# An expert stage of a fused transformer kernel: down products turned so that features are rows, router weights spread over the partitions and multiplied in before them

## The chip, the cores and the metric

One core of a Trainium2 chip runs the whole program. The metric is the time of one execution on the device in microseconds; the kernel before has a median of 548.14 us over three runs (546.66 to 549.98).

## What is computed

Two layers act on 64 sequences of 32 tokens with 128 features: pooling, attention, a context mixer and a quantised feed-forward layer, then a second layer of subject weights, attention, category weights and a mixture of experts. The change is in the last stage, whose reference is (E = 6 experts, top 2 of them, 2 shared experts, C = 2 layers that share the expert weights):

```python
for j in range(C):
    residual = xf
    gate = (xf @ router_W[j] + router_b[j]) / TEMP
    biased = gate + gate_bias[j]
    _, ids = jax.lax.top_k(biased, TOPK)
    sel = (ids[:, :, None] == jnp.arange(E)[None, None, :]).any(axis=1)
    weights = jax.nn.softmax(jnp.where(sel, gate, -jnp.inf), axis=-1)
    h = jnp.einsum('nh,ehi->eni', xf, exp_Wup) + exp_bup[:, None, :]
    h = jax.nn.silu(jnp.einsum('eni,eij->enj', h, exp_Wg) + exp_bg[:, None, :]) * h
    eo = jnp.einsum('eni,eih->enh', h, exp_Wdown) + exp_bdown[:, None, :]
    combined = jnp.einsum('ne,enh->nh', weights, eo)
    s = (xf @ share_Wup + share_bup).reshape(-1, NS, I)
    s = jax.nn.silu(s @ share_Wg + share_bg) * s
    share_out = (s @ share_Wdown + share_bdown).sum(axis=1)
    y = residual + combined + share_out
    y = y * jax.lax.rsqrt(jnp.mean(y * y, axis=-1, keepdims=True) + EPS) * norm_w[j]
    xf = y
```

## The kernel before

The five engines run one instruction list each, written out by hand, and meet only through semaphores. The 2048 tokens are four chunks of 512; the expert stage (`moe_pe`, `moe_act`, `moe_pool`, `moe_dve`) runs over eight chunks, four for each of the two layers (`NCH`), and for each chunk over eight units (two shared experts, six routed ones), so 64 units.

A unit starts with features as rows, 128 x 512. `up_gate` makes six products of 512 columns in f32r, a one-pass form of float32: each of the up and the gate product is high times high, high times low part of x, and low part of the weight times high (L1374 to L1376). ScalarE makes the SiLU of the gate (L1451), and VectorE adds the up bias and multiplies, which gives the hidden values `HH` (L1559). `down` then turns the layout: the hidden values are the loaded operand, and four plain float32 products of 128 columns, two instructions each (L1391), give the output with tokens as rows. So the router's weight of a token is a scalar per partition, and `combine` multiplies and adds each routed expert in four VectorE instructions of 128 columns into `ACC` (L1579); the shared ones sum in bank 6. TensorE runs `up_gate(u + 1)` ahead of `down(u)`, and beside a chunk's units it transposes the router weights (L1423), adds the down biases (L1431), makes the router logits (L1359) and transposes back the chunk before (L1401). After a chunk VectorE adds ACC and bank 6 (`total`, L1589), GpSimd squares (L1488), VectorE sums the squares (L1593, L1594), GpSimd takes the power -0.5 (L1490), and VectorE scales (`norm`, L1603) and finishes (L1610, L1615). GpSimd also splits x for the second layer (L1480, L1482). The router's choice is in VectorE instructions between the units (`choose`, L1521 to L1536), its exponential on ScalarE (L1456), its weights L1546 to L1548. The output is stored chunk by chunk (L1718).

Ahead of the stage `own_pe`, `own_act` and `own_dve` apply the category weights (L1284, L1290, L1298, L1309).

## Time and profile before

| | |
|---|---|
| median of three runs | 548.14 us |
| the profiled execution: its time | 546.99 us |
| its span, first to last instruction | 545.1 us |
| what lies around the span | 1.9 us |
| TensorE matmul busy | 421.3 us, 77% |
| VectorE, ScalarE, GpSimd busy | 384.4, 241.4, 172.8 us |
| mean granted TensorE clock | 0.882 of full |
| expert stage on TensorE | 361.9 to 535.4 us |

The page of the profile gives busy times and the costliest groups; the groups by line with their shapes apart give the mean of one instruction; the timeline gives the order of the instructions and the waits between them. The expert stage is the last of the program, so what it gains or loses is read in its own stretch, from about 358 us to the end. Busy times of matmuls overlap their neighbours, since they are pipelined: what one costs in a stream is the distance from the start of one weight load to the next.

### The profile page before, as it was taken

How to read it: one execution, taken by the hardware profiler on the slowest of the kernel's cores; microseconds unless marked ns; L12 is line 12 of the kernel's file. 1: busy time of each engine (PE TensorE's matmuls, PEld its weight loads, DVE VectorE, ACT ScalarE, POOL GpSimd, SP SyncE). 2: the span in 40 equal slices, each digit the busy share in tenths (PEclk: the TensorE clock that was granted, in tenths of full speed). 3: DMA queues.
4: the chain of work that ended last, by engine and by line, in shares of the span. 5: the costliest groups of instructions: out<-in, count | busy, mean ns of one | idle time of the engine just before them, and what ended most of it. 6: DMA issues, size and time to landing. Idle time of an engine off the chain costs nothing. (4 is left out here: it accounts for less than half of the span.)

```text
span 545.1 us, 9780 instructions
## 1 busy us (share of the span) xinstructions
PE 421.3 (77%) x3470; PEld 326.7 (60%) x3470; DVE 384.4 (71%) x694; ACT 241.4 (44%) x427; POOL 172.8 (32%) x138
## 2 busy tenths in 40 slices
PE   1669786799997594053797885199999999999993
PEld 0157664567776342052376674188888888887882
DVE  6736899776365775977726887039877888879775
ACT  1229787262133359946049992035223242224220
POOL 6753554229595100003314663040112111201011
PEclk9869798699798798555989996689999999999997
DMA  8200000000000111111102222100000000000000
GB/s 332 119 1 1 2 1 1 2 1 2 1 1 0 45 43 43 43 47 45 45 25 58 61 60 62 53 1 1 1 1 1 2 1 1 2 19 1 21 20 19
DMA packets 20635, 16.17 MB, mean 30 GB/s; under 512 B 2288, under 2 KB 19056, under 8 KB 20208
## 3 DMA queue, kind: packets, MB, share of 16 engines
q1 hardware_dynamic: 20592, 15.59, 8.8%
q8 instruction: 28, 0.46, 0.4%
q14 instruction: 15, 0.12, 0.1%
HBM read 14.53 MB, written 1.05 MB: 29 GB/s over the span
## 5 line engine op out<-in xcount | busy, mean ns | idle before, releaser
L1451 ACT ACTIVATE arena<-PS,small 128x512 f32<-128x512 f32 x64 | 44.0, 688 | 115.4 <-PE PS L1376 115.4
L1391 PE MATMUL PS<-t_moe,arena 128*128 128x128 f32 x512 | 69.3, 278 | 1.3 <-DVE arena L1559 1.2
L1391 PEld LDWEIGHTS PS<-t_moe,arena 128*128 128x128 f32 x512 | 64.4, 191 | 8.4 <-DVE arena L1559 4.7
L1559 DVE SCALAR_TENSOR_TENSOR arena<-PS,t_moe,arena 128x512 f32<-128x512 f32 x64 | 48.0, 750 | 25.1 <-issue 19.1
L1579 DVE SCALAR_TENSOR_TENSOR arena<-PS,arena 128x128 f32<-128x128 f32 x192 | 53.7, 343 | 3.8 <-PE PS L1391 3.7
L1374 PE MATMUL PS<-mod_high,powers 128*128 128x512 f32 x128 | 55.6, 434 | 0.0
L1376 PE MATMUL PS<-mod_high,powers 128*128 128x512 f32 x128 | 50.3, 393 | 0.0
L1375 PE MATMUL PS<-mod_low,powers 128*128 128x512 f32 x128 | 50.1, 392 | 0.0
L411 PE MATMUL PS<-arena 128*128 128x128 f32 x256 | 36.0, 286 | 9.2 <-POOL arena L511 9.2
L511 POOL TENSOR_TENSOR arena<-arena,t_const 128x1024 f32<-128x1024 f32 x16 | 30.8, 1925 | 37.9 <-ACT arena L462 37.9
L1488 POOL TENSOR_TENSOR arena<-arena 128x512 f32<-128x512 f32 x8 | 8.3, 1041 | 108.4 <-DVE arena L1589 108.4
L411 PEld LDWEIGHTS PS<-arena 128*128 128x128 f32 x256 | 34.9, 200 | 13.0 <-ACT arena L465 7.5
L521 POOL TENSOR_TENSOR arena<-arena,small 128x1024 f32<-128x1024 f32 x16 | 30.6, 1915 | 34.4 <-DVE small L544 34.4
L915 POOL TENSOR_TENSOR arena<-arena 128x960 f32<-128x960 f32 (+14 forms) x30 | 37.1, 1235 | 8.6 <-DVE arena L977 5.3
L533 DVE TENSOR_REDUCE small<-PS 128x32 f32<-128x1024 f32 x16 | 19.5, 1218 | 26.9 <-PE PS L411 26.8
L977 DVE TENSOR_TENSOR arena<-PS,arena 128x1024 f32<-128x1024 f32 (+15 forms) x32 | 22.7, 723 | 20.6 <-PE PS L659 11.4
L499 ACT ACTIVATE arena<-PS 32x128 f32<-32x128 f32 x128 | 34.3, 268 | 5.1 <-PE PS L394 3.5
L465 ACT ACTIVATE arena<-PS,small 128x256 f32<-128x256 f32 x64 | 30.8, 568 | 0.0
L1376 PEld LDWEIGHTS PS<-mod_high,powers 128*128 128x128 f32 x128 | 24.0, 188 | 5.4
L1375 PEld LDWEIGHTS PS<-mod_low,powers 128*128 128x128 f32 x128 | 24.3, 190 | 2.9
L1374 PEld LDWEIGHTS PS<-mod_high,powers 128*128 128x128 f32 x128 | 24.3, 190 | 2.8
L425 PE MATMUL PS<-arena 128*32 128x32 f32 x1024 | 14.4, 218 | 14.6 <-DVE X L555 11.3
(292 smaller groups left out, 915.6 us busy)
## 6 DMA issues: line engine op xcount, KB each, us to landing
chosen<-w_subject SPq DMA_DIRECT2D x64, 64.0 KB, 1.7
chosen<-w_category SPq DMA_DIRECT2D x64, 64.0 KB, 1.8
t_moe<-moe_w SPq DMA_DIRECT2D x1, 1625.5 KB, 13.4
X<-x_fm SPq DMA_DIRECT2D x1, 1024.0 KB, 7.1
chosen<-x_tm SPq DMA_DIRECT2D x1, 1024.0 KB, 9.3
out<-arena SPq DMA_DIRECT2D x4, 256.0 KB, 2.3
t_attn<-attn SPq DMA_DIRECT2D x2, 321.5 KB, 9.9
t_ffn<-ffn_w SPq DMA_DIRECT2D x1, 576.0 KB, 11.1
```

Source lines behind the costliest of these rows:

```text
L411: ins = pe.matmul(score_bank(j, n)[:, b * P:(b + 1) * P], Q2[j % 2][:, r], K2[j % 2][:, r], start=False, stop=b == 3)
L465: ins = act.activation(qv(Q2[j % 2])[:, :, g, :], q, ACT.Identity, bias=qbiases[i][:, g:g + 1], scale=qscales[i][:, g:g + 1])
L499: ins = act.activation(dst[32 * g:32 * g + 32, :, q, :, g, :], v[32 * q:32 * q + 32, :, g, :, :], ACT.Copy)
L511: pool.tensor_tensor(qv(K2[j % 2]), over(KRAW[j % 2].rearrange("p (b s) -> p b s", b=PB), 2, HG), over(over(K["hmask"], 1, PB), 3, S), ALU ...
L915: pool.tensor_tensor(o, o, PP[k % 4][:, 0:2 * BPC * valid].rearrange("p (b s) -> p b s", s=valid), ALU.add)\
L1374: pe.matmul(to, piece(high, k), xh, start=True, stop=False)
L1375: pe.matmul(to, piece(high, k), xl, start=False, stop=False)
L1376: pe.matmul(to, piece(low, k), xh, start=False, stop=True).then_inc(done, 1)
L1391: ins = pe.matmul(to[:, t * P:(t + 1) * P], HH[u % 3][:, t * P:(t + 1) * P], w, start=k >= 2 or (k == 0 and t == 0), stop=k >= 2, skip_gro ...
L1451: act.activation(SB[u % 3], bank(2 + u % 2), ACT.Silu, bias=gbias[:, k:k + 1]).then_inc(mo["s"], 1)
L1559: dve.scalar_tensor_tensor(HH[u % 3], bank(u % 2), bias, SB[u % 3], ALU.add, ALU.mult).then_inc(mo["hh"], 1)
L1579: ins = dve.scalar_tensor_tensor(ACC[:, r], bank(4 + v % 2)[:, r], WX[:, at_w:at_w + 1], base[:, r], ALU.mult, ALU.add)
```

## The change

1. `down` keeps features as rows. The down weights are the loaded operand, split into high and low (`DN_HIGH`, `DN_LOW`), the hidden values are split into `HI` (ScalarE copy) and `LO` (VectorE subtraction), and a unit's down is three f32r products of 512 columns that sum in one bank for the whole chunk. The two shared experts' hidden values are added on GpSimd first and take one down.
2. The router weights are multiplied in before the down products: GpSimd multiplies the SiLU output by rows `WB`. For that ScalarE copies the transposed weights out of PSUM, SyncE writes them to a row of HBM and loads that row back to all 128 partitions, three experts at a time. VectorE's four instructions per routed unit go.
3. Squares are summed over features by TensorE against ones, the power -0.5 goes out to HBM and comes back as a row for all partitions, and the norm and the residual are instructions of 512 columns. The transposes back go; the output is stored with features as rows and turned on the host.
4. The units go by pairs of chunks, four shared ones and then six of each chunk; `up_gate` runs three units ahead, with three up banks. Router groups are pairs of chunks, the first one's logits and choice lie in the category stage; of the second layer's, the logits come from y before its norm, with the squares.
5. The down weights are split on GpSimd ahead of its part of the second attention.

```diff
+        def down_weights_pool(pool):
+            pool.wait_ge(ff["down_ps"], CH)
+            pool.tensor_copy(DN_HIGH[:, 0:E * P], MW["Wdn"])
+            pool.tensor_copy(DN_HIGH[:, E * P:7 * P], MW["Sdn"]).then_inc(mo["fused"], 1)
...
+                if s is l2 and c == 2:
+                    logit_dve(dve, 0)
+                    choose_dve(dve, 0, 0)
+                if s is l2 and c == 3:
+                    choose_dve(dve, 0, 1)
+                    choose_dve(dve, 0, 2)
...
+        PAIRED = 2 * UN
+        GROUPS = [range(n, n + 2) for n in range(0, NCH, 2)]
+        AHEAD = 3
...
             def up_gate(u):
...
+                if u >= 3:
+                    pe.wait_ge(mo["hh"], u - 2)
                 if u >= 2:
-                    pe.wait_ge(mo["hh"], u - 1)
+                    pe.wait_ge(mo["s"], u - 1)
...
             def down(u):
+                n, k = unit(u)
+                if k == 0:
+                    return
+                if k == 1:
+                    pe.wait_ge(mo["low_shared"], n + 1)
...
+                    pe.wait_ge(mo["low"], expert_number(u) + 1)
+                d = hiddens(u)
+                w = 6 if k == 1 else k - 2
+                to = bank(5 + n % 2)
+                pe.matmul(to, piece(DN_HIGH, w), HI[d % 3], start=k == 1, stop=False, skip_group_check=True)
+                pe.matmul(to, piece(DN_HIGH, w), LO[d % 3], start=False, stop=False, skip_group_check=True)
+                pe.matmul(to, piece(DN_LOW, w), HI[d % 3], start=False, stop=k == UN - 1, skip_group_check=True)\
...
+            def squares(n):
+                pe.wait_ge(mo["sq"], n + 1)
+                for t in range(TPC):
+                    ins = pe.matmul(bank(7)[:, 2 * t:2 * t + 2], YSQ[:, t * P:(t + 1) * P], K["ones"][:, 0:2],
+                                    start=True, stop=True)
                 if n < CH:
+                    for t in range(TPC):
+                        ins = pe.matmul(bank(7)[:, 8 + 8 * t:8 + 8 * t + E], Y[n % 2][:, t * P:(t + 1) * P], RW1,
...
+            for u in range(ALL + AHEAD + 1):
+                if u + AHEAD < ALL:
+                    up_gate(u + AHEAD)
...
+                if u < ALL:
+                    biases(u)
+                    down(u)
...
+            def high(u):
...
+                act.activation(HI[d % 3], HH[u % 3], ACT.Copy).then_inc(mo["high"], 1)
...
+            weigh(0)
+            for v in range(ALL + 1):
+                if v < ALL:
+                    gated(v)
+                if v:
+                    high(v - 1)
...
+            def weighted(u):
+                n, k = unit(u)
+                e = k - 2
+                pool.wait_ge(mo["s"], u + 1)
+                pool.wait_ge((first_rows if e < 3 else last_rows)[n % 2], 16 * (n // 2 + 1))
+                pool.tensor_tensor(SB[u % 3], SB[u % 3], WB[n % 2][:, e * CT:(e + 1) * CT], ALU.mult).then_inc(mo["sw"], 1)
+            def add_shared(u):
...
+                pool.tensor_tensor(HH[u % 3], HH[u % 3], HH[(u - 1) % 3], ALU.add).then_inc(mo["pair"], 1)
+            def low_shared(u):
...
+                pool.tensor_tensor(LO[d % 3], HH[u % 3], HI[d % 3].bitcast(f32), ALU.subtract).then_inc(mo["low_shared"], 1)
...
+            def low(u):
...
+                dve.wait_ge(mo["high"], d + 1)
+                dve.tensor_tensor(LO[d % 3], HH[u % 3], HI[d % 3].bitcast(f32), ALU.subtract).then_inc(mo["low"], 1)
...
+            for v in range(ALL + AHEAD + 9):
+                if 0 < v <= ALL:
+                    low(v - 1)
+                if v < ALL:
+                    hidden(v)
+                for n in after(v, AHEAD):
+                    total(n)
...
+            def weight_rows(n):
+                sp.wait_ge(mo["wT"], n + 1)
+                row_written(sp.dma_start(w_rows[n, :].rearrange("(e t) -> e t", e=E), chunk(HOT, n % CH)[0:E, :]))
+                if n >= 2:
+                    sp.wait_ge(mo["sw"], E * (n - 1))
+                cut = E // 2 * CT
+                sp.dma_start(WB[n % 2][:, 0:cut], w_rows[n, 0:cut].partition_broadcast(P)).then_inc(first_rows[n % 2], 16)
+                sp.dma_start(WB[n % 2][:, cut:], w_rows[n, cut:].partition_broadcast(P)).then_inc(last_rows[n % 2], 16)
+            def rstd_row(n):
...
+                row_written(sp.dma_start(r_rows[n, :].rearrange("(p t) -> p t", t=TPC), rstd[n % 2]))
...
+                sp.dma_start(RB[n % 2], r_rows[n, :].partition_broadcast(P)).then_inc(row_in[n % 2], 16)
```

`row_written` lets SyncE wait until the row is in HBM. Each engine's list works on its step v or u; the routed units of a pair of chunks are the steps 4 to 15 of its sixteen.

## Rows read from the trace of the kernel before

**Rows 1.** The page, its first part: busy time and share of each engine.
```profile
PE 421.3 (77%) x3470; PEld 326.7 (60%) x3470; DVE 384.4 (71%) x694; ACT 241.4 (44%) x427; POOL 172.8 (32%) x138
```

**Rows 2.** Groups by line, shapes apart, 365 us to the end: busy us, mean ns | idle before.
```profile
L1391 PE MATMUL PS<-t_moe,arena 128*128 128x128 f32 x512 | 69.3, 278 | 1.3 <-DVE arena L1559 1.2
...
L1579 DVE SCALAR_TENSOR_TENSOR arena<-PS,arena 128x128 f32<-128x128 f32 x192 | 53.7, 343 | 3.8 <-PE PS L1391 3.7
...
L1559 DVE SCALAR_TENSOR_TENSOR arena<-PS,t_moe,arena 128x512 f32<-128x512 f32 x64 | 48.0, 750 | 25.1 <-issue 19.1 <-ACT arena L1451 5.7
L1451 ACT ACTIVATE arena<-PS,small 128x512 f32<-128x512 f32 x64 | 44.0, 688 | 115.4 <-PE PS L1376 115.4
```

**Rows 3.** Timeline of TensorE's weight loads, one unit: start us, length us, instructions.
```profile
369.75 0.19 PEld L1374 LDWEIGHTS PS<-mod_high,powers 128*128 128x128 f32 x1
...
370.44 1.09 PEld L1391 LDWEIGHTS PS<-t_moe,arena 128*128 128x128 f32 x8
...
371.45 0.19 PEld L1374 LDWEIGHTS PS<-mod_high,powers 128*128 128x128 f32 x1
```

**Rows 4.** Timeline, the stage's first weight load and the combine behind its last down.
```profile
361.93 0.19 PEld L1374 LDWEIGHTS PS<-mod_high,powers 128*128 128x128 f32 x1
...
535.38 1.13 DVE L1579 SCALAR_TENSOR_TENSOR arena<-PS,arena 128x128 f32<-128x128 f32 x4 [0.50 <-PE PS L1391]
```

**Rows 5.** Timeline, the weight loads of sixteen logit products.
```profile
363.20 3.77 PEld L1359 LDWEIGHTS PS<-t_moe,H 128*128 128x128 f32 x32
```

**Rows 6.** Groups by line from 365 us: transposed weights, eight chunks; bias products, four chunks.
```profile
L1423 PE MATMUL PS<-t_const,arena 128*8 128x128 f32 x32 | 4.8, 272 | 0.0
...
L1431 PE MATMUL PS<-t_moe,arena 8*128 8x128 f32 x32 | 4.6, 283 | 0.0
```

**Rows 7.** Timeline: a VectorE subtraction, a ScalarE copy, and a hand-off between the two.
```profile
249.39 0.84 ACT L1684 ACTIVATE powers<-t_moe 128x768 fp32r<-128x768 f32 x1
...
359.03 0.69 DVE L1498 TENSOR_TENSOR mod_low<-H,mod_high 128x512 fp32r<-128x512 f32 x1
...
364.97 0.69 ACT L1451 ACTIVATE arena<-PS,small 128x512 f32<-128x512 f32 x1
...
365.76 0.75 DVE L1559 SCALAR_TENSOR_TENSOR arena<-PS,t_moe,arena 128x512 f32<-128x512 f32 x1 [2.83 <-ACT arena L1451]
```

**Rows 8.** Groups by line from 365 us: GpSimd's two operations, and ScalarE's table loads.
```profile
L1488 POOL TENSOR_TENSOR arena<-arena 128x512 f32<-128x512 f32 x8 | 8.3, 1041 | 108.4 <-DVE arena L1589 108.4
L1490 POOL TENSOR_TENSOR arena<-arena 128x4 f32<-128x4 f32 x8 | 8.1, 1008 | 15.8 <-DVE arena L1594 15.8
...
L1456 ACT ACT_TABLE_LOAD x3 | 3.8, 1283 | 0.1
```

**Rows 9.** Timeline, VectorE beside GpSimd: once one operand from SBUF, once two.
```profile
442.81 1.28 POOL L1482 TENSOR_TENSOR mod_low<-arena,mod_high 128x512 fp32r<-128x512 f32 x1
442.94 1.12 DVE L1579 SCALAR_TENSOR_TENSOR arena<-PS,arena 128x128 f32<-128x128 f32 x4
...
453.40 1.04 POOL L1488 TENSOR_TENSOR arena<-arena 128x512 f32<-128x512 f32 x1 [9.30 <-DVE arena L1589]
...
453.70 0.80 DVE L1548 TENSOR_TENSOR arena<-arena 128x48 f32<-128x48 f32 x1
```

**Rows 10.** Groups by line from 365 us: the same VectorE line, twice the columns.
```profile
L1548 DVE TENSOR_TENSOR arena<-arena 128x96 f32<-128x96 f32 x1 | 0.3, 261 | 0.0
```

**Rows 11.** Timeline of the category stage: VectorE's bias addition of chunk 1.
```profile
359.86 0.69 DVE L1309 TENSOR_TENSOR H<-PS,arena 128x512 f32<-128x512 f32 x1
```

**Rows 12.** The page: GB/s in 40 slices, and issues with KB and us to landing.
```profile
GB/s 332 119 1 1 2 1 1 2 1 2 1 1 0 45 43 43 43 47 45 45 25 58 61 60 62 53 1 1 1 1 1 2 1 1 2 19 1 21 20 19
...
X<-x_fm SPq DMA_DIRECT2D x1, 1024.0 KB, 7.1
...
out<-arena SPq DMA_DIRECT2D x4, 256.0 KB, 2.3
```

**Rows 13.** Timeline, VectorE's last instruction; the span ends 2.8 us after it.
```profile
541.62 0.69 DVE L1615 TENSOR_TENSOR arena<-arena,PS 128x512 f32<-128x512 f32 x1
```

561 lines of the change are left out of this document (319 added, 242 removed).

## Prediction

> **What bounds the kernel now.** I read the page first, then the groups by line of the last stage, then its timeline. On the page TensorE is the busiest engine, and VectorE is close behind it [rows 1]; both are averages over seven stages, so only the stretch of the expert stage counts, 361.9 to 535.4 us, 173.5 us for 64 units, or 43.4 us for sixteen [rows 4]. In it the groups by line show that ScalarE waits 115.4 us for TensorE and that the down products wait for nobody (1.3 us in all); VectorE, with 53.7 us of combining and 48.0 us of hidden values, is second [rows 2]. The timeline shows TensorE's beat: three loads of 512-column products take 370.44 - 369.75 = 0.69 us, so 0.23 each, and the eight instructions of a down take 371.45 - 370.44 = 1.01 us [rows 3]. A unit is thus some 2.3 us, 37 of the 43.4 us; the rest are logits, transposes and bias products. TensorE bounds the stage, and the path to the end is its list.
>
> **TensorE's list after.** A down becomes three products of 512 columns, 0.69 us for 1.01, and 64 of them become 56, since the shared ones are paired: 64 x 1.01 = 64.6 us become 56 x 0.69 = 38.6, less 26 us. The back transposes go: 32, which I price as the others, 4.8 us for 32 [rows 6], less 4.8. Small products grow: sixteen logit products (two loads each) took 3.77 us, 0.118 a load [rows 5]; before there are 64 loads, 7.5 us. After there are 32 for layer 1 and, with the squares, eight a chunk and eight more for layer 2's logits in four chunks: 128, or 15.1 us, more by 7.6. Bias products keep their columns, 1.15 us a chunk, and weight transposes 0.6 [rows 6]. The list is shorter by 23 us. A full round of two chunks is 16 x 1.38 + 14 x 0.69 + 2.3 + 1.2 + 3.8 (two chunks' squares with logits) = 39.1 us, later ones 1.9 less: call it 38, for the 43.4 of before.
>
> **The new loop between VectorE and ScalarE.** This is where I think most of the gain is limited. VectorE's list is low(v-1), hidden(v), low(v), and low(v) needs ScalarE's copy of hidden(v). So no routed unit can be shorter than hidden, copy and low in a row: 0.75 [rows 2], a copy between SBUF and f32r that took 0.84 for 768 columns, so about 0.63 for 512, and 0.69 for the subtraction [rows 7]. Hand-offs: VectorE started 0.10 us after ScalarE's end (364.97 + 0.69 to 365.76) [rows 7]; two of them, 0.2. The loop is 2.07 + 0.2 = 2.27 us at the top and, where the overlap of neighbours hides part, 2.15 at the bottom; I take 2.25. TensorE needs 2.07 for the same unit, so it no longer leads there. VectorE's extra work (total, choice, norm) is put between hidden and low, where it would wait 0.8 us for the copy anyway, so much of it is hidden: total is free, the choice of a group (about 1.4, 1.8 and 1.2 us in three units) costs 0.6 + 1.0 + 0.4 = 2 us a round. ScalarE's exponential brings two table loads of 1.28 us [rows 8] and stands between two copies, where ScalarE has 2.25 - 0.69 - 0.63 = 0.9 us to spare: 2 x 1.28 + 0.24 - 0.9 = 1.9 us a round in three of four rounds. VectorE's four combines (53.7 us in all) go [rows 2], but they lay beside TensorE and bought no time before.
>
> GpSimd gets 48 products by the spread weights at 1.04 [rows 8], 50 us, and additions, shared low parts and squares: some 25 us in a round of 38, so it doesn't bound by its sum. Its order costs something at the change from shared to routed units: addition 1.04, weighted 1.04, hidden 0.75, hand-offs, 3.05 us from one hidden to the next, then 2.4. The four shared units take 5.1 us at TensorE's pace (up/gate 1.38, down 0.69, up/gate 1.38, SiLU, hidden). A round by this loop: 5.1 + 3.05 + 2.4 + 10 x 2.25 = 33.05, plus 2 and 1.9 of above and 0.8 for the second layer's norm: 37.7.
>
> **What GpSimd does to VectorE's instructions.** A VectorE subtraction with both operands in SBUF that met a running GpSimd one took 0.80 us and ended at 454.50, just after GpSimd's at 454.44 [rows 9]; the same line took 0.26 us for twice the columns where nothing ran beside it [rows 10]. An instruction with PSUM as one operand ran 1.12 us beside GpSimd, four times its 0.34 less overlap, undisturbed [rows 9]. Every low(v) has both operands in SBUF, and GpSimd now works 1.04 us of each 2.25. In the even beat they just miss: the gate's SiLU starts when ScalarE has copied, 0.69 us, and low runs in that same time, so the weighted product begins as low ends. Only GpSimd's extra work (squares, power, split: five or six a round, 0 to 0.7 us each) stands in low's way: 0 to 4 us a round, and I take 1.2. A round is then 38.9 us, and TensorE's 38 beside it makes the two nearly equal; I take 39.
>
> The Trainium skill has this as a rule: "SBUF — State Buffer", in "Who interferes with whom", says that a VectorE instruction with two SBUF inputs and a GpSimd instruction that reads SBUF exclude each other for their whole length. Rows 9 agree (0.80 us for 0.26). Taken for every unit it gives a time of its own, the second rival below.
>
> **Start of the stage.** In the category stage VectorE's addition of chunk 1 ends at 360.55 [rows 11]. Sixteen loads of logits follow (1.9 us by rows 5), so the last additions and the stage's first product come 2 us later, near 363.9. Then the choice of two chunks (about 4.3 us of small instructions, with an addition of 0.69 between) and the exponential: weights at 370.5. TensorE holds up_gate(2) for them; before it had them later, but waited for nothing. ScalarE must load the SiLU table (1.28), make two SiLUs and copy the weights: 372.9. SyncE's row: bounded by the 2.3 us of a 256 KB store above [rows 12] and, below, by nothing shorter in these rows; I take 1.9, so 374.8. The spread of three experts, 768 KB: at 332 GB/s of the first slice 2.4 us plus 1.8 to land, 4.2; from X's 1024 KB in 7.1 us about 7 [rows 12]; take 5.6. So the first weighted product starts at 380.4, hidden(4) ends at 382.3. TensorE has seven up/gates, one shared down and the second logits to do till then, so part of this wait is covered; without that cover it would all be lost.
>
> **The sum.** Hidden(4) at 382.3; to hidden(15) 11 x 2.25 + 0.8 for the shared low part + 2 + 1.9 = 29.5; to hidden(19) 5.1: 416.9. Two rounds of 39: 494.9. The last twelve: 3.05 + 2.4 + 22.5 + 2 for norms and GpSimd: 524.9. Copy, low and last down: 0.1 + 0.63 + 0.1 + 0.69 + 0.7 = 2.2: 527.1, for 535.3 of before. TensorE's list alone from the same point gives about 524.
>
> **The tail grows.** Before it takes 545.1 - 535.3 = 9.8 us. After: total 0.69, squares 1.04, TensorE's eight loads 0.95 and 0.45 to its result, scaling 0.2, power 1.01, row out 1.8, row spread over the partitions 2.3 (256 KB, like the store) [rows 12], norm 0.75, residual 0.69, hand-offs 0.4, and store and end 2.8 [rows 13]: 13.1. The span is 540.2 us, with 1.9 around it 542.1, 4.9 less than its own 546.99. The median of the runs lies 1.2 above that execution, which makes 543.3; I say 543.
>
> **Edits at nothing.** The split of the down weights on GpSimd (copy and subtraction of 896 columns, about 3.5 us) waits for the last feed-forward down; GpSimd has no attention work until the subject stage is over, some 10 us later. If that cover were gone it costs its 3.5 us. SyncE's broadcasts need 1.75 MB a chunk in about 19 us, 92 GB/s, which is under the 332 GB/s shown [rows 12]. SyncE holds rstd rows and weight rows in one list; each has six units or more, over 13 us, before it is needed. The norm's loads shrink by 127 KB behind other loads.
>
> **The rivals.**
> (a) Only TensorE counts: locks and extras fall into its gaps. Rounds of 38 and a last part by its list: 539 us. For it: the three units of lead, and three buffers of everything. Against: the loop has 2.25 for TensorE's 2.07.
> (b) Slower: low and weighted get out of step, and low waits for GpSimd in each unit, as in rows 9. The wait is up to 2.25 + x, where weighted ends when low should start; worked from 1.04 held in each beat it is 0.6 us in the worst case, 44 units: 26 us, 569 us; where it hits half of them, 556. It decides from 0.15 us a unit on (44 x 0.15 = 6.6 us eats the gain). For it: TensorE's bursts (squares, bias) shift the beat. Against: after a collision the order falls back into the even beat, as VectorE holds ScalarE's next SiLU back.
> (c) Hand-offs dearer than the 0.10 seen, since several semaphores stand before each instruction: 2.5 us a unit, 44 x 0.25 = 11 us, 554.
> (d) The spread rows come late: reading one row 128 times at 60 GB/s, the most that a middle slice shows [rows 12], would make a chunk 29 us: over 600. It decides under 92 GB/s.
> (e) The change doesn't shorten TensorE's downs (the three products don't run at 0.23): 56 x 0.3 = 17 us back, 555. The six products of the same form beside them speak against it.
>
> **Chances.** My forecast, 538 to 548, 0.42; (a) 0.24; (b) 0.17, (c) 0.10, (d) 0.04, (e) 0.03. What a measurement of this kernel can tell from no change is 0.5%, 2.7 us: faster is below 545.4, slower above 550.9. Faster: (a) 0.24 and 0.29 of the forecast's; same: 0.13 of it and 0.04 of (b) and (c); slower: 0.30. The range leaves out two in ten: (d), the heavy end of (b), and a little below (a): 533 to 562. The likeliest case's own range is 538 to 548.
>
> **What would show it.** In the profile after: down loads 0.23 us apart; from one low to the next 2.2 to 2.3 us with ScalarE's copy between; mean low 0.69 if they miss GpSimd, over 0.85 if (b); the idle of VectorE before low put down to ScalarE; first weighted product near 380 us with a wait for DMA; last down near 527, tail 13 us. Wrong if waits for the row loads recur in later chunks, if TensorE's granted clock falls below full after its waits at the start, or if GpSimd's product with spread rows takes more than 1.04.

## The result, and the profile after

The changed kernel takes 572.66 us (median of 4, 571.06 to 574.86) where the kernel before takes 548.66 in the same session (median of 4, 546.66 to 549.98): a ratio of 1.044, interval 1.0395 to 1.0492. The forecast was 543.0 with a range of 533 to 562. Sign and range are both missed. The profiled execution spans 571.0 us, 30.8 more than the 540.2 of the prediction's sum.

The page after: busy time of each engine, and two kinds of transfer issue with KB each and the us to landing (answering to [rows 1] and [rows 12]).

```profile
PE 418.3 (73%) x3110; PEld 305.0 (53%) x3110; DVE 373.0 (65%) x529; ACT 276.4 (48%) x492; POOL 255.8 (45%) x205
...
chosen<-w_rows SPq DMA_DIRECT2D x16, 768.0 KB, 5.2
...
chosen<-r_rows SPq DMA_DIRECT2D x8, 256.0 KB, 3.9
```

Against [rows 1] GpSimd is busy for 83 us more and ScalarE for 35, but both are still the least busy of the four; TensorE and VectorE have less to do than before. So the time is in waits between the engines. The groups by line from 345 us on, shapes apart, say which:

```profile
L1599 POOL TENSOR_TENSOR arena<-arena,chosen 128x512 f32<-128x512 f32 x48 | 59.7, 1245 | 46.6 <-ACT arena L1535 46.5
...
L1717 DVE SCALAR_TENSOR_TENSOR arena<-PS,t_moe,arena 128x512 f32<-128x512 f32 x64 | 47.6, 745 | 31.3 <-POOL arena L1599 15.1 <-ACT arena L1535 12.2 <-PE PS L1453 3.5
L1724 DVE TENSOR_TENSOR splits<-arena,splits 128x512 fp32r<-128x512 f32 x48 | 46.7, 974 | 26.1 <-ACT splits L1548 25.4
...
L1548 ACT ACTIVATE splits<-arena 128x512 fp32r<-128x512 f32 x56 | 35.2, 629 | 56.9 <-DVE arena L1717 53.3 <-POOL arena L1604 3.5
L1470 PE MATMUL PS<-splits,down_high 128*128 128x512 f32 x56 | 26.0, 464 | 7.8 <-DVE splits L1724 7.8
```

L1599 is the product by the spread weights, L1717 hidden, L1724 the routed low part, L1548 the copy to f32r, L1470 the first down product. The low part takes 974 ns on average, with 693 as its median, and L1599 1245 with a median of 1094: both have a tail of long instances. TensorE, which waited for nobody at its down products in [rows 2] (1.3 us), now waits 7.8 us for low.

Where the 30.8 us lie, from the starts of hidden in the timeline (384.02 for unit 4, 422.98 for 19, 470.44 for 35, 518.16 for 51, 550.80 for 63), each ending 0.75 later (units are numbered from 0, and a round is the sixteen units of a pair of chunks):

| stretch | predicted | measured | off by |
|---|---|---|---|
| end of hidden(4) | 382.3 | 384.8 | +2.5 |
| to the end of hidden(19) | 34.6 | 39.0 | +4.4 |
| two rounds of sixteen units | 78.0 | 95.2 (47.5 and 47.7) | +17.2 |
| last twelve units | 30.0 | 32.6 | +2.6 |
| to the end of the last down | 2.2 | 3.1 | +0.9 |
| tail | 13.1 | 16.4 | +3.3 |

The differences add up to the 30.8 us, but for rounding.

The rounds carry it. Within a round most units are as fast as forecast or faster. This is the even beat in the timeline after (start us, length us, instruction, idle before):

```profile
400.12 1.09 POOL L1599 TENSOR_TENSOR arena<-arena,chosen 128x512 f32<-128x512 f32 x1 [1.03 <-ACT arena L1535]
...
401.61 0.69 DVE L1724 TENSOR_TENSOR splits<-arena,splits 128x512 fp32r<-128x512 f32 x1 [0.70 <-ACT splits L1548]
402.22 0.74 DVE L1717 SCALAR_TENSOR_TENSOR arena<-PS,t_moe,arena 128x512 f32<-128x512 f32 x1
402.24 1.10 POOL L1599 TENSOR_TENSOR arena<-arena,chosen 128x512 f32<-128x512 f32 x1 [1.03 <-ACT arena L1535]
403.00 0.63 ACT L1548 ACTIVATE splits<-arena 128x512 fp32r<-128x512 f32 x1 [0.84 <-DVE arena L1717]
403.67 0.69 DVE L1724 TENSOR_TENSOR splits<-arena,splits 128x512 fp32r<-128x512 f32 x1 [0.70 <-ACT splits L1548]
```

Low and GpSimd's product just miss each other, low takes 0.69 and a unit 2.05 us (401.61 to 403.67), as the prediction has it (2.25). The round is lost in single units. Hidden(19) to hidden(35), interval by interval: 4.26, 3.34, 2.04, 4.50, 3.79, 3.85, 2.20, 4.40, 3.41, 2.93, 2.04, 2.05, 2.06, 0.76, 3.32, 2.51. What stands in six of the long ones, from the same timeline:

```profile
432.09 1.50 POOL L1633 TENSOR_TENSOR arena<-arena,small 128x4 f32<-128x4 f32 x1
...
434.24 1.29 POOL L1592 TENSOR_TENSOR mod_low<-arena,mod_high 128x512 fp32r<-128x512 f32 x1
434.58 1.50 DVE L1724 TENSOR_TENSOR splits<-arena,splits 128x512 fp32r<-128x512 f32 x1 [1.21 <-ACT splits L1548]
...
435.49 2.59 POOL L1599 TENSOR_TENSOR arena<-arena,chosen 128x512 f32<-128x512 f32 x2
...
437.12 0.75 DVE L1717 SCALAR_TENSOR_TENSOR arena<-PS,t_moe,arena 128x512 f32<-128x512 f32 x1 [1.04 <-POOL arena L1599]
...
439.19 1.25 POOL L1599 TENSOR_TENSOR arena<-arena,chosen 128x512 f32<-128x512 f32 x1 [1.11 <-ACT arena L1535]
439.52 1.47 DVE L1724 TENSOR_TENSOR splits<-arena,splits 128x512 fp32r<-128x512 f32 x1
...
442.98 1.09 POOL L1599 TENSOR_TENSOR arena<-arena,chosen 128x512 f32<-128x512 f32 x1 [2.54 <-ACT arena L1535]
443.03 1.08 DVE L1678 TENSOR_SCALAR arena<-arena 128x48 f32<-128x48 f32 x1
...
446.19 1.28 ACT L1552 ACT_TABLE_LOAD   x1
...
453.02 1.28 POOL L1592 TENSOR_TENSOR mod_low<-arena,mod_high 128x512 fp32r<-128x512 f32 x1
453.04 1.81 DVE L1724 TENSOR_TENSOR splits<-arena,splits 128x512 fp32r<-128x512 f32 x1
...
456.19 1.04 POOL L1626 TENSOR_TENSOR arena<-arena 128x512 f32<-128x512 f32 x1 [0.38 <-DVE arena L1731]
456.21 1.56 DVE L1724 TENSOR_TENSOR splits<-arena,splits 128x512 fp32r<-128x512 f32 x1
```

In the unit at 4.50 us, the longest of the round, GpSimd does the power (L1633), the rounding copy and the subtraction of the second layer's split (L1592) before the product by the weights, which starts at 435.49, 1.5 us after its SiLU has ended (434.03). In the units at 3.79 and 3.85 us the small instructions of the choice of experts push low back until GpSimd has started on the next product: low at 439.52 takes 1.47, which is the rest of GpSimd's 1.25 and its own 0.69. A 48-column instruction of the choice (L1678) takes 1.08, and ends 0.04 after the product beside it; another of its shape, L1681, takes 0.18 with nothing on GpSimd beside it. Two table loads are in the unit at 4.40; GpSimd's split (L1592) and squares (L1626) hold low in those at 3.41 and 2.93.

TensorE's granted clock also changed. Before it is 1.00 of full speed in every stretch from 365 to 535 us. After, it isn't in the rounds (window views: the stretch, then busy time of PE, PEld, DVE, ACT and POOL, the granted clock, the DMA share and GB/s; first the kernel before, then the changed one):

```profile
420.00:440.00 20.00, 20.00 (x133) 17.60 (x133) 15.03 (x40) 4.85 (x8) 3.81 (x4) 1.00 0.01 1
```

```profile
384.00:423.00 39.00, 36.27 (x162) 27.11 (x161) 26.42 (x48) 21.32 (x33) 18.00 (x16) 1.00 0.27 89
423.00:470.00 47.00, 40.96 (x182) 30.64 (x181) 33.23 (x53) 22.16 (x35) 28.45 (x24) 0.96 0.25 79
470.00:518.00 48.00, 43.37 (x177) 32.20 (x176) 32.76 (x52) 22.89 (x36) 27.63 (x24) 0.89 0.26 78
518.00:554.00 36.00, 31.51 (x131) 22.31 (x130) 24.95 (x32) 15.55 (x26) 21.19 (x18) 0.97 0.21 66
```

The lower level, 0.50 or 1.2 GHz, is granted around 429 to 432, 477 to 480 and 497 to 503 us, where the 512-column products stand 0.43 us apart instead of 0.23. TensorE had stood still for 0.69, 0.69 and 1.79 us shortly before; after waits of 1.45, 1.80 and 1.66 us in the first round it stayed at full speed. By the clock of the windows that is some 4 us of the first round and 11 of the second (an estimate), and yet the second is only 0.2 us longer.

The tail after, from the same timeline of the last 18 us:

```profile
554.01 0.63 PE L1472 MATMUL PS<-splits,down_low 128*128 128x512 f32 x1
...
556.63 1.84 PE L1494 MATMUL PS<-t_const,arena 128*128 128x2 f32 x8 [1.99 <-POOL arena L1626]
...
558.75 1.86 POOL L1633 TENSOR_TENSOR arena<-arena,small 128x4 f32<-128x4 f32 x1 [2.27 <-DVE arena L1742]
...
562.26 0.34 SPq L1882 DMA_DIRECT2D chosen<-r_rows  x1
...
566.22 1.13 DVE L1756 SCALAR_TENSOR_TENSOR arena<-arena,t_moe,chosen 128x512 f32<-128x512 f32 x1 [5.76 <-DMA chosen<-r_rows]
```

It is longer mainly by three terms: the squares' products 1.84 us, for the 1.4 priced, with the granted clock at its lower level, 1.2 GHz (0.50 in the window from 554 to 571, where TensorE had been stopping before it); GpSimd's power 1.86 for 1.01, beside a VectorE instruction of the other half of the norm; and the spread row 3.9 us for 2.3.

### The profile page after: what moved, and what is told of

Its sections match the earlier page's. It is cut to its first block, busy times and chain, and to the rows that moved or that the text cites. A ratio compares the mean times of both kernels' runs of the same rounds, so it can differ in the third digit from the quotient of the medians.

```text
span 571.0 us, 9094 instructions
## 1 busy us (share of the span) xinstructions
PE 418.3 (73%) x3110; PEld 305.0 (53%) x3110; DVE 373.0 (65%) x529; ACT 276.4 (48%) x492; POOL 255.8 (45%) x205
## 4 chain that ended last, share of the span: by engine, by line
PE 31%; SPq 22%; issue 19%; DVE 15%; POOL 7%; ACT 3%; DMA 2%; POOLq 0%; DVEq 0%; ACTq 0%
SPq L1852 5%; SPq L1851 5%; SPq L1857 5%; SPq L1858 5%; POOL arena L1599 4%; PE PS L1451 2%; PE PS L666 2%; PE PS L1296 2%; PE PS L1452 2%; PE PS L1453 2%; SPq L1850 2%; PE PS L718 1%; DVE arena L1717 1%; PE PS L422 1%; DVE small L552 1%
## 5 line engine op out<-in xcount | busy, mean ns | idle before, releaser
L1599 POOL TENSOR_TENSOR arena<-arena,chosen 128x512 f32<-128x512 f32 x48 | 59.7, 1245 | 46.6 <-ACT arena L1535 46.5
L1717 DVE SCALAR_TENSOR_TENSOR arena<-PS,t_moe,arena 128x512 f32<-128x512 f32 x64 | 47.6, 745 | 31.3 <-POOL arena L1599 15.1
L1724 DVE TENSOR_TENSOR splits<-arena,splits 128x512 fp32r<-128x512 f32 x48 | 46.7, 974 | 26.1 <-ACT splits L1548 25.4
L1548 ACT ACTIVATE splits<-arena 128x512 fp32r<-128x512 f32 x56 | 35.2, 629 | 56.9 <-DVE arena L1717 53.3
L1451 PE MATMUL PS<-mod_high,powers 128*128 128x512 f32 x128 | 52.9, 413 | 5.7 <-ACT arena L1535 5.7
L1452 PE MATMUL PS<-mod_low,powers 128*128 128x512 f32 x128 | 51.8, 405 | 0.0
L1453 PE MATMUL PS<-mod_high,powers 128*128 128x512 f32 x128 | 51.8, 404 | 0.0
L523 POOL TENSOR_TENSOR arena<-arena,t_const 128x1024 f32<-128x1024 f32 x16 | 30.8, 1925 | 33.1 <-ACT arena L473 33.1
L422 PE MATMUL PS<-arena 128*128 128x128 f32 x256 | 37.4, 293 | 9.1 <-POOL arena L523 9.1
L422 PEld LDWEIGHTS PS<-arena 128*128 128x128 f32 x256 | 36.4, 208 | 12.9 <-ACT arena L476 7.4
L1825 POOL TENSOR_TENSOR powers<-arena,powers 128x1024 fp32r<-128x1024 f32 x1 | 2.3, 2343 | 70.5 <-ACT small L1821 70.5
L1451 PEld LDWEIGHTS PS<-mod_high,powers 128*128 128x128 f32 x128 | 25.2, 196 | 14.1 <-issue 8.6
L1470 PE MATMUL PS<-splits,down_high 128*128 128x512 f32 x56 | 26.0, 464 | 7.8 <-DVE splits L1724 7.8
L476 ACT ACTIVATE arena<-PS,small 128x256 f32<-128x256 f32 x64 | 30.8, 567 | 0.0
L1453 PEld LDWEIGHTS PS<-mod_high,powers 128*128 128x128 f32 x128 | 25.2, 197 | 5.7
## 6 DMA issues: line engine op xcount, KB each, us to landing
t_moe<-moe_w SPq DMA_DIRECT2D x1, 1498.5 KB, 12.9
```

The source lines that it names most:

```text
L422: ins = pe.matmul(score_bank(j, n)[:, b * P:(b + 1) * P], Q2[j % 2][:, r], K2[j % 2][:, r], start=False, stop=b == 3)
L476: ins = act.activation(qv(Q2[j % 2])[:, :, g, :], q, ACT.Identity, bias=qbiases[i][:, g:g + 1], scale=qscales[i][:, g:g + 1])
L1451: pe.matmul(to, piece(high, k), xh, start=True, stop=False)
L1452: pe.matmul(to, piece(high, k), xl, start=False, stop=False)
L1453: pe.matmul(to, piece(low, k), xh, start=False, stop=True).then_inc(done, 1)
L1548: act.activation(HI[d % 3], HH[u % 3], ACT.Copy).then_inc(mo["high"], 1)
```

## The experiments

The theories to tell apart. The port: low and GpSimd's product exclude each other (the rival (b) on record), and that alone costs the time. The extras: the choice, the shared pair on GpSimd, the table loads and GpSimd's squares each make a unit long, port or no port. The lists: VectorE's and ScalarE's orders tie each low to the copy before it, and another order would open the loop. And TensorE's own list. Gains below are differences of ratios times 548 us. One difference carries about 3 us of uncertainty, since each interval is 0.3 to 0.5% to either side.

**GpSimd's product as a store only.** It writes 1024 zeros a partition and reads nothing; the multiplication by router weights is left out.

```
- pool.tensor_tensor(SB[u % 3], SB[u % 3], WB[n % 2][...], ALU.mult).then_inc(mo["sw"], 1)
+ if u > 4:
+     pool.wait_ge(mo["sw"], expert_number(u))
+ pool.memset(chosen[:, 14 * CT:16 * CT], 0.0).then_inc(mo["sw"], 1)
```

> GpSimd's weighted product (two SBUF reads, 1.09 us) becomes a memset of 1024 columns (about 0.87 us, no read), so the router weights are left out of the hidden values; every wait and its place stay. Theory A (the shared port is most of the loss): the 48 low subtractions fall from a mean of 0.97 to 0.69 us, a round from 47.6 to about 41, and the time from 572.7 to about 547. Theory B (the serial order hidden, copy, low on VectorE and ScalarE is most of it): low falls too, but the stops at the choice, at the table loads and after them stay, the round is 44 to 46, the time 559 to 566.

560.73 us, ratio 1.026 (1.0227 to 1.0291): 10 us of the 24. The groups by line from 345 us, then its timeline:

```profile
L1601 POOL MEMSET chosen<- 128x1024 f32 x48 | 45.8, 954 | 47.6 <-ACT arena L1535 46.7
...
L1726 DVE TENSOR_TENSOR splits<-arena,splits 128x512 fp32r<-128x512 f32 x48 | 38.1, 793 | 26.0 <-ACT splits L1548 25.3
```

```profile
434.32 0.95 POOL L1601 MEMSET chosen<- 128x1024 f32 x1 [1.04 <-ACT arena L1535]
434.52 0.69 DVE L1726 TENSOR_TENSOR splits<-arena,splits 128x512 fp32r<-128x512 f32 x1
```

Low starts in the middle of a running memset and takes its undisturbed 0.69. The unit at 3.79 becomes 2.86; the rounds fall from 47.5 and 47.7 to 45.0 and 43.8, not to 39.

Two things keep the 10 us from being a clean price. The small instruction of the choice is held even by the memset:

```profile
437.17 0.95 POOL L1601 MEMSET chosen<- 128x1024 f32 x1 [1.91 <-ACT arena L1535]
...
437.25 0.91 DVE L1680 TENSOR_SCALAR arena<-arena 128x48 f32<-128x48 f32 x1
```

And TensorE's clock is at its lower level for less of the second round than in the changed kernel: 1.00 from 470 to 518 us, for 0.89. Where the two traces have the same share of it, the store saves 1.5 us (from hidden(4) to hidden(19)), 2.4 (first round) and 3.0 (last twelve units); where the shares differ, in the second round, 4.0. So some 7 us are not the clock's.

**The same with GpSimd busy as long as before.** A memset of 128 columns goes ahead of the 1024, 205 + 955 ns by the profile, near the 1.09 to 1.10 of the product. The router weights are left out again.

```
+ pool.memset(wT[:, 7 * P:8 * P], 0.0)
  pool.memset(chosen[:, 14 * CT:16 * CT], 0.0).then_inc(mo["sw"], 1)
```

> As the first run with a memset, but with a second memset of 128 columns before it, so that GpSimd works as long as with the weighted product (1.05 to 1.1 us) and reads nothing (router weights left out). If the 12 us were the shared port, the time stays at 560 to 562; if they were the 0.14 us by which the memset was shorter, it goes back towards 567 or more.

561.72 us, 1.0255 (1.0211 to 1.0299), the same as the shorter one, and low again at 797 ns:

```profile
L1727 DVE TENSOR_TENSOR splits<-arena,splits 128x512 fp32r<-128x512 f32 x48 | 38.2, 797 | 28.2 <-ACT splits L1548 27.5
```

So the 10 us are not for the product being 0.15 us shorter; what is left is that it no longer reads SBUF.

**VectorE's order turned round**: hidden(v) ahead of low(v-1). Everything is computed.

```
+ if v < ALL:
+     hidden(v)
  if 0 < v <= ALL:
      low(v - 1)
- if v < ALL:
-     hidden(v)
```

> VectorE does hidden(v) before low(v-1) in place of after it, so ScalarE's copy of one unit runs beside VectorE's hidden of the next. Nothing is left out. Theory B: the loop of 2.05 us is gone, extra work on VectorE or ScalarE is absorbed by slack, a round goes from 47.6 to 40 to 42 us and the time to 545 to 552. Theory A: low still has two SBUF operands and now meets GpSimd's product more often, mean low 0.97 or more, round 45 or more, time 562 or more.

568.79 us, 1.0408 (1.0377 to 1.0439): 2 us, within the uncertainty.

**ScalarE a unit ahead**: SiLU of v+1 before the copy of v-1, with the kernel's order on VectorE, and with the one above.

```
- for v in range(ALL + 1):
+ for v in range(ALL + 2):
      if v < ALL:
          gated(v)
-     if v:
-         high(v - 1)
+     if v > 1:
+         high(v - 2)
```

> ScalarE's order alone (SiLU of v+1 before the copy of v-1), VectorE's list as it was. If ScalarE's order alone is the tight one, most of the gain of both together is here, 552 to 560; if both loops must be opened, it gains under 5 us (568 or more), as the swap alone did.

> Two orders are changed, nothing is left out: VectorE does hidden(v) before low(v-1), and ScalarE does the SiLU of unit v+1 before the copy of unit v-1, so neither engine holds the next unit's first step behind the last unit's second. Theory C (each engine's list is a loop of its own; the swap on VectorE alone gained only 4 us since ScalarE's SiLU still stands behind the copy, and GpSimd's product behind the SiLU): stops of one engine no longer add, a round goes from 47.6 to 41 to 43 us, time 545 to 555. Theory A (shared port): with GpSimd running ahead it meets low more often; round 46 or more, time 563 or more.

With both, 583.76 us, 1.065 (1.0594 to 1.0712); with ScalarE's alone 587.41, 1.072 (1.0682 to 1.0764). Both are slower than the changed kernel, by 11 and 15 us. The theory of the lists falls: opening the even loop this way gains nothing. The groups of the run with both orders turned:

```profile
L1548 ACT ACTIVATE splits<-arena 128x512 fp32r<-128x512 f32 x56 | 34.9, 622 | 1.7 <-DVE arena L1717 1.3
L1470 PE MATMUL PS<-splits,down_high 128*128 128x512 f32 x56 | 27.0, 483 | 24.9 <-DVE splits L1724 20.4 <-POOL splits L1609 4.5
```

ScalarE no longer waits for hidden at its copy (1.7 us, for 56.9), but each copy comes later, and with it low; TensorE waits 24.9 us at its downs where it waited 7.8. Here it counts how soon a unit's low is done, not how freely the engines run.

**Both orders with the store in place of the product.** The router weights are left out.

> Both orders opened as above, and the weighted product made a memset (router weights left out), so no GpSimd instruction of a routed unit reads SBUF. Against the run with both orders: theory A says the lock is then the larger part, 15 us or more between the two; theory C says 5 to 10 us, and the round comes down to TensorE's list of 38 to 40 us, time 535 to 545.

567.36 us, 1.0343 (1.0298 to 1.0389): 17 us under the same order with the product. The port may cost more where the path of a unit is longer; but the trace with the product has TensorE's clock at 0.93 and 0.96 in its rounds and this one at 1.00, so a part can be the clock's.

**The shared pair's addition and low part on VectorE**, in the kernel's order and with hidden ahead of low; everything is computed.

```
- elif k == 1:
-     add_shared(v)
- if 0 < v <= ALL and unit(v - 1)[1] == 1:
-     low_shared(v - 1)
...
+ if k == 1:
+     dve.wait_ge(mo["hh"], u + 1)
+     dve.tensor_tensor(HH[u % 3], HH[u % 3], HH[(u - 1) % 3], ALU.add).then_inc(mo["pair"], 1)
```

> The addition of the two shared hidden values and their low part go from GpSimd to VectorE; nothing is left out. If GpSimd's order (addition, weighted, low part, weighted) sets the change from shared to routed units, the 7.6 us from hidden(19) to hidden(21) become about 5 and the time falls by 8 to 10 us to about 563. If TensorE sets that stretch, since it comes late into the shared units, the time falls by 3 at most. A copy that VectorE waits for inside the shared units could cost 1 us a chunk: 575.

> VectorE's swapped order (alone 4 us) and the shared addition and low part on VectorE (alone 4 us) together, nothing left out. If the two act at different places, 564 to 566; if they share one slack, 568.

568.23 us, 1.0386 (1.036 to 1.0413), and 566.73, 1.0339 (1.0296 to 1.0381): 3 and 6 us, the first at the edge of what can be told. The change from shared to routed units falls from 7.6 to 6.1 us (2.99 and 3.09); the last two shared units take 4.38 and 1.44 in place of 3.32 and 2.51, the same together. In the trace of the second, TensorE's granted clock is 1.00 in the whole stage, and everything is computed: so the clock alone doesn't explain the 24 us, of which 18 are still there.

**No table loads**: a Copy in place of the exponential, so the router weights are wrong in size.

```
- act.activation(TA, TA, ACT.Exp)
+ act.activation(TA, TA, ACT.Copy)
```

> ScalarE's exponential of the router becomes a copy, so the two table loads of 1.28 us beside it go in all four groups (the exponential is left out of the weights). If they stand in the loop, hidden(26) to hidden(27) falls from 4.40 to about 2.1 us, three times, and one load goes ahead of the stage: 6 to 9 us less, 564 to 567. If the loop has slack there, under 2 us.

569.68 us, 1.0427 (1.0407 to 1.0448): 1 us, nothing that can be told. But the loads had cost what the rows say. In the first stretch the unit falls from 4.40 to 2.05 and hidden(4) to hidden(15) from 29.4 to 27.0. In the round after it the unit falls to 3.89 only, and TensorE's clock is 0.57 in the window from 449 to 453 us, after a wait of 3.48, where the changed kernel has 1.00; two later units, hidden(30) and hidden(32), then take 3.09 and 3.40 for 2.04 and 2.06. The lower clock comes at another place in this run, and with it goes the gain of the round.

**The choice's comparisons left out** for three of the four groups of chunks; their router weights are then not those of the two best.

```
+ if g and part < 2:
+     return
  if part == 0:
      dve.wait_ge(mo["logit"], g + 1)
```

> For the groups after the first the comparisons of the router's choice (nine small VectorE instructions, about 3 us a group) are left out, so their choice is the first group's. In the changed kernel hidden(23) to hidden(25) takes 3.79 and 3.85 us where the even beat has 2.05. If VectorE's list is a loop with no slack, these fall to about 2.1 each: 3 groups x 3.5 = 10 us less, 562. By the cover that the prediction counted (0.8 us a unit) it would be 2 us a round, 6 us: 567.

562.05 us, 1.0261 (1.0219 to 1.0304): 10 us, for 3.5 a group in the timeline. The units at 3.79 and 3.85 become 2.06 and 2.05.

**The squares and layer 2's copy on ScalarE**; everything is computed. For the squares:

```
- pool.tensor_tensor(YSQ, Y[n % 2], Y[n % 2], ALU.mult).then_inc(mo["sq"], 1)
+ act.activation(YSQ, Y[n % 2], ACT.Square).then_inc(mo["sq"], 1)
```

> Two things that stand in GpSimd's list before a weighted product go to ScalarE: the squares of a chunk (1.04 us) and the rounding copy of the second layer's x (0.6 us). Nothing is left out. If GpSimd's list is what holds hidden(20), (23), (28) and (29), 1 to 2 us each, the round falls by 2 to 3 us and the time by 6 to 10, to 563 to 567. ScalarE has 0.7 us of room a unit, so if its list is as tight, nothing is gained or 2 us lost.

567.09 us, 1.0334 (1.0282 to 1.0387): 6 us. The units at 4.26, 4.50 and 2.93 become 3.26, 2.77 and 2.04, so GpSimd's list is what held them: 3.6 us a round. A part is lost again at units 28, 30 and 32 (3.90, 3.05 and 3.39 for 3.41, 2.04 and 2.06), behind a stretch at the lower clock (0.57 from 446 to 454).

**The low part left out**, and the product on it: a down is two products and waits for ScalarE's copy.

```
- pe.wait_ge(mo["low"], expert_number(u) + 1)
+ pe.wait_ge(mo["high"], hiddens(u) + 1)
- pe.matmul(to, piece(DN_HIGH, w), LO[d % 3], start=False, stop=False, skip_group_check=True)
```

> The low part of the hidden values and its product are left out in all units (down is two products, and waits for ScalarE's copy), so the hidden values keep f32r's precision only. Theory D (the path of a unit from its up product to its down, 6.4 us, has under 2 us of slack in the 8.3 us that TensorE's lead of three units gives, and every extra beyond it stops TensorE): the path shortens by 0.7 to 1.8 us a unit, TensorE's list by 56 x 0.23 = 13 us, the round comes to 38 to 40 us and the time to 535 to 545. If GpSimd's and ScalarE's extras set the stops by themselves: 553 to 560.

551.94 us, 1.008 (1.0046 to 1.0115): 20 us, between the two ranges expected. It is still not faster than the kernel before, though low is gone and TensorE's list is 12.9 us shorter (56 x 0.23). Its groups show what then holds VectorE, GpSimd's product:

```profile
L1596 POOL TENSOR_TENSOR arena<-arena,chosen 128x512 f32<-128x512 f32 x48 | 52.7, 1103 | 48.3 <-ACT arena L1532 48.2
L1710 DVE SCALAR_TENSOR_TENSOR arena<-PS,t_moe,arena 128x512 f32<-128x512 f32 x64 | 48.0, 751 | 85.5 <-POOL arena L1596 54.3 <-ACT arena L1532 15.7 <-PE PS L1453 8.4
```

**Four at once**: the store in place of the product, the shared pair on VectorE, three groups' comparisons out, Copy for the exponential.

> Four single steps together: weighted product as a memset, comparisons of the choice and exponential left out after the first group, shared addition and low part on VectorE. The single gains were 12, 10.6, 3.0 and 4.4 us. If they are separate stops, they add to 30 us: 543. If they overlap (while one stops the pipeline another waits its turn anyway), 548 to 553, and what is left against TensorE's list of 38 us a round is GpSimd's squares, power and split.

545.43 us, 0.9956 (0.9929 to 0.9983), with rounds of 39.6 and 38.3. The single gains are 10 + 3 + 10 + 1 = 24, together they bring 27: within the uncertainty they add up. TensorE's granted clock is 1.00 through all of its rounds. With the four gone the kernel runs at the pace that the prediction gave it, which is luck in part: the 39 of the prediction held 3.9 us for a choice and tables that are gone here. Its groups:

```profile
L1717 DVE SCALAR_TENSOR_TENSOR arena<-PS,t_moe,arena 128x512 f32<-128x512 f32 x64 | 47.6, 746 | 5.7 <-POOL chosen L1601 2.6 <-ACT arena L1535 1.4 <-PE PS L1453 1.0
...
L1731 DVE TENSOR_TENSOR splits<-arena,splits 128x512 fp32r<-128x512 f32 x48 | 39.0, 812 | 25.8 <-ACT splits L1548 25.1
```

**The roles exchanged**: VectorE multiplies by the weights, GpSimd makes the routed low parts. Everything is computed.

```
- pool.tensor_tensor(SB[u % 3], SB[u % 3], WB[n % 2][...], ALU.mult).then_inc(mo["sw"], 1)
+ pool.tensor_tensor(LO[d % 3], HH[(v - 1) % 3], HI[d % 3].bitcast(f32), ALU.subtract).then_inc(mo["low"], 1)
...
+ dve.tensor_tensor(HH[u % 3], HH[u % 3], WB[n % 2][...], ALU.mult).then_inc(mo["sw"], 1)
```

> Nothing is left out: VectorE multiplies the hidden values by the spread weights itself (0.69 us), and GpSimd makes the low part of routed units (1.1 to 1.3 us) in its place. The path of a unit is as long as before, the two still read SBUF beside each other, but hidden no longer waits for GpSimd's list, where squares, power and split stand. If GpSimd's place in front of hidden is what costs, 555 to 562; if the whole length counts (theory D), no change: GpSimd's list now delays down instead, 568 to 578.

570.64 us, 1.0411 (1.0377 to 1.0445): no gain that can be told. The groups have nearly the same two lengths, on the other engines' lines:

```profile
L1621 POOL TENSOR_TENSOR splits<-arena,splits 128x512 fp32r<-128x512 f32 x48 | 60.0, 1257 | 56.4 <-ACT splits L1548 56.2
...
L1720 DVE TENSOR_TENSOR arena<-arena,chosen 128x512 f32<-128x512 f32 x48 | 48.3, 1006 | 1.7
```

**VectorE alone on the path.** VectorE multiplies hidden by the spread weights and writes the f32r operand of the down itself; it adds the shared pair as well. Copy, low part and the product on it are left out, so the hidden values enter the down at f32r's precision only. GpSimd keeps the squares, the power and the splits.

```
+ dve.tensor_tensor(HI[d % 3], HH[u % 3], WB[n % 2][...], ALU.mult).then_inc(mo["high"], 1)
- high(v - 1)
...
- weighted(v)
...
- low(v - 1)
```

> VectorE multiplies the hidden values by the spread weights (or adds the shared pair) and writes the down operand in f32r itself; ScalarE's copy, the low part and its product are left out, and GpSimd has only squares, power and split. The path from the up product to the down is SiLU 0.69, hidden 0.75, product 0.69 and hand-offs, 3.6 with the up/gate for 6.4; TensorE's list is 16 x 1.38 + 14 x 0.46 + 7 = 35.5 us a round. Theory D: TensorE is never stopped for long in a round, 36 to 38 us, time 520 to 532, so faster than both kernels. If the choice and the tables still stop it as now (3.5 and 1 us a round), 535 to 545.

536.08 us (535.49 to 537.23), 0.9794 (0.9771 to 0.9817): faster than both kernels, than the one before by 2.1%, if that precision is enough for the use. It isn't the 520 to 532 of the short path alone, but inside the range with the choice and the tables. Rounds take 38.4 and 37.5. A group and a window:

```profile
L1708 DVE TENSOR_TENSOR splits<-arena,chosen 128x512 fp32r<-128x512 f32 x48 | 36.5, 760 | 3.2 <-PE PS L1469 1.6
```

```profile
423.00:460.00 37.00, 34.33 (x164) 26.57 (x163) 29.93 (x53) 14.12 (x20) 7.46 (x8) 1.00 0.30 101
```

Against the window from 423 to 470 us of the changed kernel, GpSimd has 7.5 us in a round for 28.5, VectorE is 81% busy (29.93 of 37) for 71%, and the clock is 1.00 for 0.96.

**Its third product put back.** The high product of the down is summed twice, so the down is wrong in value; the list is that of the change again, on the short path.

```
+ pe.matmul(to, piece(DN_HIGH, w), HI[d % 3], start=False, stop=False, skip_group_check=True)
```

> The kernel with VectorE's weighting, with a third down product of 512 columns on the same operand put back (the high product is summed twice, so the down is off by that), 0.23 us a down. If the short path is what counts, TensorE's list alone grows: 14 x 0.23 = 3.2 us a round, 41 to 42, the time 546 to 549. If the short list was what made it fast, TensorE's stops return as well: a round of 44 or more, 558 or more.

545.44 us, 0.9945 (0.9916 to 0.9975): 8 us more than without it, where the list alone could give at most 12.9. The stops of the changed kernel don't come back, with rounds of 40.6 and 39.7. So of the 36 us between the change and the version above, some 8 are the product on TensorE. The other 27 are what this version took away besides: the shorter way from SiLU to down, the shared pair's work on GpSimd (3 us by itself), the meetings of low with GpSimd's product (up to 10 by themselves), and TensorE's time at the lower clock, which is 1.00 in its rounds too. How they divide was not tested.

## Why the prediction missed

The step that failed is the pricing of what stands between the even units, and the idea that it falls into gaps so that TensorE's list of 38 us nearly bounds a round. In the first round GpSimd's squares, power and split were priced at 1.2 us and take 4.7, the choice at 2 and takes 3.5, the change to routed units at 5.45 and takes 7.6, the shared units at 5.1 and take 8.65.

**TensorE's list: right.** Down products run 0.22 to 0.23 us apart (loads at 470.60, 470.82 and 471.05), and the four-at-once run reaches rounds of 38.3 and 39.6 where the list was priced at 38. What is wrong is that this is the bound. In the window from 423 to 470 us TensorE stands still for 6.0 us (40.96 busy of 47), where the window before (420 to 440) has no gap.

**The even beat: right in form, dear by a tenth.** 2.05 us measured for 2.25. That gave the sum 2 us a round in hand (luck), which hid part of the errors below.

**"The choice of a group costs 0.6 + 1.0 + 0.4 = 2 us a round": failed.** It is 3.5 (3.79 and 3.85 where 2.06 and 2.05 stand without it), 10 us in all. The step priced it as VectorE's time less the wait for the copy. With the store in place of the product the two units still take 2.86 and 3.68, 2.4 over the beat: 0.7 of it is the small instruction that the memset holds too (0.91 for 0.18), and the rest is the chain itself, beyond the cover. The other 1.1 is that a low which the choice has pushed back meets GpSimd's next product, and that wasn't priced.

**"In the even beat they just miss", "0 to 4 us a round, and I take 1.2": failed in size.** The even beat does miss, as argued. But units 23, 28 and 29, which carry GpSimd's extra work, take together 4.7 us more than three even ones, and with the squares and the copy on ScalarE the units at 4.50 and 2.93 fall to 2.77 and 2.04. The cost is not low's wait alone: the product itself starts late behind that work. And in the round from 423 to 470 us low met a GpSimd instruction in six units of twelve (the lows at 429.18, 434.58, 439.52, 450.34, 453.04 and 456.21 take 1.48, 1.50, 1.47, 1.10, 1.81 and 1.56 us), so 4.8 us a round over their 0.69. Over the stage low is longer by 48 x (974 - 693) = 13.5 us and the product by 48 x (1245 - 1094) = 7.2, and the runs without the reading give 10 us back. This is rival (b), given 0.17; the sign set for it, a mean low over 0.85, came with 0.974, and it accounts for 7 to 10 of the 24 us. Half of the units are hit, as in its case of 556 us; the 17 above that are the other terms, on which that sum rested too. "After a collision the order falls back into the even beat" held: 2.05 follows within a unit or two. The Trainium skill says in "SBUF — State Buffer", "Who interferes with whom", that a VectorE instruction with two SBUF inputs contends with a GpSimd instruction that reads SBUF and not with one that only writes it. The traces agree: low takes 1.47 us for 0.69 beside the product, and 0.69 beside the memset.

**"The four shared units take 5.1 us": failed.** 9.6 us in the first round, and 8.65 in the next. In the stretch 411 to 425 us TensorE has no gap: it works off squares, bias products and downs that had piled up, which the step had put elsewhere. With the four extras gone these units still take 8.6 us, TensorE busy throughout at a clock of 1.00, and 10.9 in the version with VectorE alone on the path. So this length is TensorE's list and no loss by itself; the loss is that TensorE stands still in the routed units, and can't catch up here. **The change to routed units**, priced 3.05 + 2.4 = 5.45, takes 7.6: addition and low part of the pair on GpSimd (1.29 and 1.09) stand ahead of the first weighted product. Moved to VectorE they give 3 us.

**Tables: priced 1.9 a round, 2.35 in the interval**, and 2.35 in the first stretch of the run without them; over the whole kernel that run gains only 1 us (1.0427 against 1.0443), with the lower clock at another place.

**TensorE's clock: at full in the sum.** The prediction named a clock under full as a sign of being wrong, without a price. It is 0.96, 0.89 and 0.97 in the stretches of the rounds, where the kernel before has 1.00. The first stretch, at 1.00, is already 4.4 us late, and the two rounds are equally long at 0.96 and 0.89, so it isn't the main cause. It seems to cost something: in the second round hidden(46), (48), (49) take 2.42, 2.51 and 0.97 us for 2.04, 2.06 and 0.76 in the first, 1.0 us behind the stretch at 497 to 503. No run changed the clock by itself, and its share of the 24 us stays open; it is under the 6 us by which the run at 1.00 in the whole stage is shorter, if that run is taken as a bound. The other sign named, GpSimd's product over 1.04, came as well, with a mean of 1.245 and a median of 1.094.

**Round and sum.** Ten routed units with everything between took 31.2 us for the 28.4 priced, the change 2.15 more than priced, the shared units 3.5 more: 8.5 of the 8.6 by which a round of 47.6 exceeds "I take 39". Each was written down as a term on its own, and each was too small. The choice reaches the end in full (10 us), where the prediction thought that a part would fall into gaps; for the tables the whole shows less than the units do. A unit's path is up/gate 1.38, SiLU 0.69, product 1.09, hidden 0.75, copy 0.63, low 0.69, down 0.69 and some hand-offs, 6.4 us. TensorE issues down(u) behind up/gate(u+3), so four up/gates and four downs lie in its list from the start of a unit's up/gate to the end of its down, 8.3 us (4 x 2.07). So some 2 us of slack stand behind each unit, under the length of two instructions on the way, and a unit that carries an extra and a collision spends them. This is argued from the rows, not shown; what the runs show is in line with it: a path made longer costs 11 to 15 us (ScalarE a unit ahead), and of the 27 us of the version with TensorE's list unchanged a part is the shorter path.

**The start and the tail.** Hidden(4) is 2.5 us late, since the stage itself starts later by about that (first category product at 355.65, for 353.12 before). In the other traces with the list of the changed kernel up to there that product stands between 352.9 and 356.4, so this is the spread between executions and no cost of the change. The weights are there at 373.9, and the first weighted product at 382.84 waits in GpSimd's list, not for the rows; (d) is excluded, with rows landing in 5.2 us for the 5.6 taken. The tail is 16.4 for 13.1, by the three terms shown above.

**The other rivals.** (a), only TensorE, fell: the round is 9 us over its list. (c): VectorE starts as early as 0.04 us after ScalarE's end (403.00 + 0.63 to 403.67). (e): the downs run at 0.23 (its 17 us would make 560 on a forecast of 543, not the 555 written).

What stays open: how the 27 us of the short path divide, and what the lower clock costs. The layer-2 split and the power on GpSimd were not moved by themselves either.

## What to carry to other kernels

Before a step is moved to another engine, lay out the way of one tile from its first product to its last and set it against the lead of the busiest engine; where the slack is an instruction or two, expect an extra on any engine of that way to be paid, however idle the engine is on the page. Try two elementwise steps in a row on VectorE alone before giving them to VectorE and GpSimd in turn: here low and the product held each other when both read SBUF. When TensorE begins to stand still, look at its granted clock too, and look at it again in each experiment, since a gain in one place can be lost to a lower clock in another. And a collision that "just misses" in the even beat is to be priced at every unit that carries an extra instruction, not at the mean.

## What the runs showed of the hardware

- A VectorE subtraction of 512 columns from two SBUF operands waits inside its own length: 1.47, 1.81 and 1.56 us for 0.69. The trace shows it as busy time, not as idle.
- A VectorE TENSOR_SCALAR of 48 columns with one SBUF tensor took 1.08 us beside GpSimd's product, ending 0.04 us after it, and 0.91 beside a memset, ending 0.04 us after that too, for 0.18 to 0.2 alone. So it is held by a GpSimd instruction that only writes, which the two-input subtraction is not.
- GpSimd is held too: its power of four columns took 1.86 us beside a VectorE instruction of 1.12 with two SBUF inputs, and a median of 1.02 over its eight instances.
- A GpSimd memset of 1024 columns (0.95 us) ran beside such a subtraction without lengthening it.
- Spreading a row from HBM over the 128 partitions, 256 KB in all, took 3.9 us from issue to landing, half more than a store of the same size (2.5); 768 KB took 5.2.
- TensorE's granted clock fell to 0.50 for stretches of the stage once TensorE had waits in it: 0.96, 0.89 and 0.97 in the three stretches from 423 us on, and 1.00 throughout in the kernel before, whose TensorE waits there for 0.43 us at the longest.
